# A four-layer graph network at its edges: the relational layer split in two passes, with last-edge gathers left out

## The diff under test

`relate` becomes two passes. The first keeps the projected source messages (`keep["src"]`) and the loop product (`keep["dst"]`) in SBUF; the second is `aggregate`, which the attention layers already used, with the comparisons stored by layer 0 (`sel`) and sums that cross tiles repaired at the tile's ends, so every edge has the whole sum. The factor deg^-0.5 is worked out with the keys and multiplied into `coef`. `hold_ix`, the carried comparisons and the last-edge gathers go; layer 2's attention runs with `whole=True`, which leaves two holds out. A GpSimd memset (256 words a partition) stands behind each gather or scatter in the keys, in `relate` and in the outputs. The first pass and the outputs are unrolled, with rings of 7 and 8. In `aggregate` half of the end-row transfers move to the sync queue, and the sigmoid runs two blocks behind instead of one.

```diff
 # keys: scatters of the first map, degree, coef
             for c in range(T):
                 eng.indirect_dma_start(out=t["maps"], ...
+                if c:
+                    eng.wait_ge(s_idle, c)
+                nc.gpsimd.memset(IDLE[:, :], 0.0).then_inc(s_idle, 1)
...
+            done(v.scalar_tensor_tensor(deg, HL[:, :], 1.0, FO[:, :], ALU.add, ALU.subtract))
+            done(v.tensor_scalar(half, deg, -0.5, None, ALU.mult))
+            done(v.tensor_scalar(root.bitcast(I32), deg.bitcast(I32), -0.5, 1597463007.0, ALU.mult, ALU.add))
+            for step in range(3):
...
-                v.tensor_scalar(k["coef"][:, bass.ds(b * J, J), :], PC[:, 0:J * BASES].rearrange("p (j b) -> p j b", j=J), 1.0, None, ALU.mult).then_inc(s_loop, 1)
+                v.tensor_tensor(k["coef"][:, bass.ds(b * J, J), :], PC[:, 0:J * BASES].rearrange("p (j b) -> p j b", j=J),
+                                NORM[:, bass.ds(b * J, J), :].to_broadcast([P, J, BASES]), ALU.mult).then_inc(s_loop, 1)
 # aggregate
+            eng.wait_ge(s_part, BANKS)
+            end_sums(eng, range(J // 2))            # on the sync queue
             stream(eng, (load, 0), *([(store_sel, 2)] if first else []), (store, 3))
...
-            stream(eng, (messages, 0))
+            if weighted:
+                stream(eng, (messages, 0))
...
+                    v.scalar_tensor_tensor(A[:, g, :, :], PS[g][:, :, :], 0.0, A[:, g, :, :], ALU.max, ALU.add).then_inc(s_next, 1)
...
-            stream(eng, (widen, 0), *([(squash, 1)] if sigmoid else []))
+            stream(eng, (widen, 0), *([(squash, 2)] if sigmoid else []))
 # relate, new
+        def _(eng):                                   # gpsimd
+            for b in range(BLOCKS):
+                g = b % RING
+                eng.wait_ge(s_load[g], uses(b) * 32)
+                for j in range(J):
+                    m = b * J + j
+                    if b:
+                        eng.wait_ge(s_over[j], 16 * b)
+                    eng.indirect_dma_start(out=A[:, g, SRC, j, :], out_offset=None, in_=t[f"d{r}"], ...
+                    if m:
+                        eng.wait_ge(s_idle, m)
+                    nc.gpsimd.memset(IDLE[:, :], 0.0).then_inc(s_idle, 1)
...
+            def mix(b):                               # vector
+                for base, j in ((base, j) for half in range(0, J, 2) for base in range(1, BASES) for j in (half, half + 1)):
...
+                    v.scalar_tensor_tensor(keep["src"][:, m, :], PB[j][:, base, :], k["coef"][:, m, base:base + 1], keep["src"][:, m, :],
+                                           ALU.mult, ALU.add).then_inc(s_mix, 1)
+            for n in range(BLOCKS + 3):
+                if n <= BLOCKS:
...
+                    mo.turn(eng, lambda m: A[:, n % RING, m // J, m % J, :], n, BLOCKS - 1)
+                if 0 <= n - 3:
+                    residual(n - 3)
+                    mix(n - 3)
...
+            def loop(b):                              # scalar
+                eng.wait_ge(s_mm, b * 2 + 2)
+                nc.scalar.activation(keep["dst"][:, b * J:(b + 1) * J, :], PM[DST][:, :, :], ACT.Copy).then_inc(s_loop, 1)
+            def base(b):
...
+                    nc.scalar.activation(keep["src"][:, m, :], PB[j][:, 0, :], ACT.Copy, scale=k["coef"][:, m, 0:1]).then_inc(s_base, 1)
 # edge_messages
+                wait(eng, s_out[g], (b // GE) * (16 * J))
+                carry_waits(eng, w)
+                eng.dma_start(A[:, g, DST, :, :], block_rows(t[f"d{r}"], b)).then_inc(s_dst[g], 16)
...
                     gather(b, g, MAP, SRC, j, s_over[g])
-                    gather(b, g, HOLD, DST, j, s_hold[g])
 # edge_outputs
+    RING, BANKS = 8, 2
...
-                wait(eng, s_ix, b + 1)
-                wait(eng, s_out_in, b + 1)
...
+                    if m:
+                        eng.wait_ge(s_idle, m)
+                    nc.gpsimd.memset(IDLE[:, :], 0.0).then_inc(s_idle, 1)
 # layers
+def layer1_at_edges(nc, w, k, t):
+    with ExitStack() as ctx:
+        keep = held(nc, ctx, "layer1", C)
+        relate(nc, w, k, t, 3, keep)
+        aggregate(nc, w, k, t, 3, "relate", 1, keep, None, None, False, False)
...
-        attend(nc, w, k, 4, HEADS, keep, wm, ws, False)
+        attend(nc, w, k, 4, HEADS, keep, wm, ws, True)
```

More of the change, by code:

```diff
@@ new lines, in _ @@
+            deg, half, root = (DEG[:, n, :] for n in range(3))
+            done(v.scalar_tensor_tensor(deg, HL[:, :], 1.0, FO[:, :], ALU.add, ALU.subtract))
+            done(v.tensor_scalar(half, deg, -0.5, None, ALU.mult))
+            done(v.tensor_scalar(root.bitcast(I32), deg.bitcast(I32), -0.5, 1597463007.0, ALU.mult, ALU.add))
+            for step in range(3):
+                done(v.tensor_tensor(HV[:, :], root, root, ALU.mult))
+                done(v.tensor_tensor(HV[:, :], HV[:, :], half, ALU.mult))
+                last = v.scalar_tensor_tensor(root, HV[:, :], 1.5, root, ALU.add, ALU.mult)
+                if step < 2:
+                    done(last)
@@ L411, in _ @@
+            last.then_inc(s_shape, 1)
+            eng.wait_ge(s_pe, 14)
+            done(v.tensor_copy(NORM[:, :, 0], PS[:, 384:384 + T]))
             done(v.tensor_scalar(f["dst_ix"][:, 0:T], k["dst_col"][:, :], float(N - 1), None, ALU.min))
@@ L1114, in apply_scalar @@
                                       scale=self.rstd[:, g, n:n + 1]).then_inc(self.s_normed[side], 1)
[L1117 to L1156, removed]
 class Moments:
@@ L1632, in aggregate, with end_sums @@
         sel_rows = lambda b: t["sel"][bass.ds(number(b) * P, P), :]
-        ON_ACT = 13 if H == 1 else 0
+        ON_ACT = 13 if weighted and H == 1 else 0
+        MADE = BLOCKS if weighted else 0
         in_bank = lambda n: range(n * J, min(n * J + J, BLOCKS))
+        s_rows_in = sem("rows_in")
+        def end_sums(eng, tiles):
+            for j in tiles:
+                for s in range(2):
+                    eng.dma_start(ENDT[j:T:J, s, :], PART[2 * j + s:2 * j + s + 1, 0:BLOCKS, :]).then_inc(s_endt, 16)
         @block.sync
@@ L1740, in _ @@
                         last.then_inc(s_own_act, 1)
+                if n == BANKS - 1:
+                    if weighted:
+                        eng.wait_ge(s_ms, BLOCKS)
+                    for s, row in enumerate((0, P - 1)):
+                        eng.dma_start(ENDT[:, 2 + s:3 + s, :], keep["src"][row:row + 1, :, 0:C]).then_inc(s_rows_in, 16)
                 eng.wait_ge(s_part_pe, n + 1)
@@ L1743, in _ @@
             eng.wait_ge(s_part, BANKS)
[L1744 to L1749, removed]
+            end_sums(eng, range(J // 2, J))
             eng.wait_ge(s_new, 1)
@@ L1824, in relate @@
[L1824 to L1830, removed]
@@ L1831, in relate @@
-        block = ctx.enter_context(nc.Block())
+        IDLE, s_idle = sb("idle", [P, 256]), sem("idle")
+        mo = Moments(nc, ctx, pre + "mo", w, SHORT, 2 * J)
+        PT = [ps(f"pt{s}", [P, J, C]) for s in range(2)]
+        PM = [ps(f"pm{s}", [P, J, C]) for s in range(2)]
+        PB = [ps(f"pb{j}", [P, BASES, C]) for j in range(J)]
+        s_tp, s_ht, s_mm, s_next, s_loop, s_basis, s_base, s_mix = (sem(n) for n in "tp ht mm next loop basis base mix".split())
+        s_normed = [sem(f"normed_{side}") for side in ("src", "dst")]
@@ new lines, in relate, with there @@
+        s_load, s_out = ([sem(f"{n}{g}") for g in range(RING)] for n in ("load", "out"))
+        s_over = [sem(f"over{j}") for j in range(J)]
+        block = ctx.enter_context(nc.Block())
+        cols = lambda j: slice(j * C, (j + 1) * C)
+        uses = lambda b: b // RING + 1
+        mixed = lambda b, base, j: (b * J // 2 + j // 2) * 2 * (BASES - 1) + (base - 1) * 2 + j % 2 + 1
+        def there(eng, b):
+            for j in range(J):
+                eng.wait_ge(s_over[j], 16 * (b + 1))
+            eng.wait_ge(s_load[b % RING], uses(b) * 32)
@@ L1854, in _, with load @@
-            stream(eng, (load, 0), (store, 4))
-            for g in range(GE):
-                eng.wait_ge(s_out[g], 32 * ROUNDS_E)
+            def load(b):
+                g = b % RING
+                if b >= RING:
+                    eng.wait_ge(s_out[g], (uses(b) - 1) * 16)
+                    eng.wait_ge(s_normed[DST], b - RING + 1)
+                for side, table in ((SRC, f"s{r}"), (DST, f"d{r}")):
+                    eng.dma_start(A[:, g, side, :, :], block_rows(t[table], b)).then_inc(s_load[g], 16)
@@ L1858, in _ @@
+            for b in range(RING):
+                load(b)
+            for b in range(BLOCKS):
+                eng.wait_ge(s_next, b + 1)
+                eng.dma_start(block_rows(t[f"s{r + 1}"], b), A[:, b % RING, SRC, :, :]).then_inc(s_out[b % RING], 16)
+                if b and b - 1 + RING < BLOCKS:
+                    load(b - 1 + RING)
+            for g in range(RING):
+                eng.wait_ge(s_out[g], 16 * len(range(g, BLOCKS, RING)))
         @block.gpsimd
         def _(eng):
-            def mean(b, g):
-                wait(eng, s_deg, b + 1)
```

(166 more changed lines are left out.)

236 lines of the change are left out of this document (68 added, 168 removed).

## The computation

```python
# x (50000, 128); 12,500 edges sorted by dst; every layer is x + f(relu(layernorm(x)))
deg = jnp.maximum(segment_sum(ones, dst, 50000), 1.0)
deg_isqrt = deg ** (-0.5)
x = x + L0(h, edges)        # three attention layers with a sigmoid
# L1, relational:
loop_message = h @ loop_weight
hb = einsum('ni,bio->bno', h, basis_weights)            # 4 bases
msg = sum_b coefficients[rel_type][:, b, None] * hb[b][src]
node_repr = segment_sum(msg, dst) * deg_isqrt[:, None] + loop_message
x = x + relu(node_repr)
x = x + L2(h, edges)        # attention, 8 heads
# L3: h[src], |h[dst] - h[src]| -> W_edge, segment_sum, count, W_lin
x = x + L3(h, edges)
```

## The kernel as it stood

| what | value |
|---|---|
| time, median of 3 | 3954.9 us |
| the profiled execution | 3923.35 us, span 3921.4 us |
| busy: TensorE, VectorE, ScalarE, GpSimd | 2263.7, 2282.0, 1610.7, 2157.8 us |
| first key scatters of GpSimd | 57.4 to 186.1 us |
| relational layer, its 25 residual additions | 2275.5 to 2614.4 us |
| layer 2: attention's "hold" passes | 2874.61 to 2883.16 us, 2922.49 to about 2930.3 us |
| layer 2: aggregation, first to last work | 2944.72 to 3055.5 us |
| message stage, its 25 combining additions | 3088.0 to 3703.0 us |
| output stage, its scatters | 3758.5 to 3910.0 us |

### Its profile

How to read it: one execution, slowest core, us unless ns; L and a number is a source line. 1 busy time by engine, 2 the same in 40 slices (tenths; PEclk the granted TensorE clock), 3 DMA queues, 4 the chain that set the end, 5 groups by cost and what they waited for, 6 DMA issues and landing times. The chain is left out here.

```text
span 3921.4 us, 53964 instructions
## 1 busy us (share of the span) xinstructions
PE 2263.7 (58%) x12833; PEld 1777.4 (45%) x12833; DVE 2282.0 (58%) x8009; ACT 1610.7 (41%) x3565; POOL 2157.8 (55%) x2121
## 2 busy tenths in 40 slices
PE   1035899999898565465565567754526443344333
PEld 1023676676677554364464444434425332233222
DVE  4154999999898785334345378866575333333233
ACT  0005999999997573223323322324411222122100
POOL 3618765575564332581185255546500588888755
PEclk9998999999999786577577588887756666666665
DMA  2140122332231454651663733333304333333253
GB/s 64 27 181 20 44 90 87 100 103 87 87 92 39 133 157 116 161 139 42 186 174 87 203 95 99 87 98 81 90 16 118 109 74 64 75 74 65 51 145 117
DMA packets 569029, 380.48 MB, mean 97 GB/s; under 512 B 51389, under 2 KB 511942, under 8 KB 568386
## 3 DMA queue, kind: packets, MB, share of 16 engines
q1 hardware_dynamic: 510050, 329.99, 28.7%
q0 software_dynamic: 56000, 46.29, 6.4%
q10 hardware_dynamic: 2720, 1.23, 0.2%
HBM read 249.08 MB, written 153.32 MB: 103 GB/s over the span
## 5 line engine op out<-in xcount | busy, mean ns | idle before, releaser
L1309 POOL DMA_INDIRECT p_a<-t_d,k_map_ix x300 | 309.1, 1030 | 291.3 <-DMA p_a<-t_d 241.1
L807 POOL TENSOR_TENSOR a_rs<-a_ve,w_neg_half 128x16 f32<-128x16 f32 x113 | 330.1, 2922 | 241.7 <-DVE a_ve L743 227.7
L833 ACT ACTIVATE a_nr<-a_xb,a_nm,a_rs 128x128 f32<-128x128 f32 x882 | 369.9, 487 | 26.1 <-POOL a_nm L809 26.1
L2064 POOL DMA_INDIRECT e_a<-t_d,e_ix x200 | 210.4, 1052 | 277.1 <-DMA e_a<-t_s 219.2
L895 PE MATMUL a_ps<-w_ident,a_nr 128*128 128x128 f32 x1568 | 245.6, 280 | 128.8 <-DVE a_xb L754 47.3
L903 PE MATMUL a_ps<-a_ht,w_aug 128*128 128x512 f32 x588 | 312.7, 616 | 2.4 <-DVE a_ht L710 2.4
L895 PEld LDWEIGHTS a_ps<-w_ident,a_nr 128*128 128x128 f32 x1568 | 179.9, 143 | 277.0 <-issue 244.5
L1431 PE MATMUL p_pm<-w_aug,p_ht 128*128 128x130 f32 (+1 forms) x1600 | 277.1, 343 | 7.6 <-ACT p_ht L1392 3.8
L710 DVE TENSOR_TENSOR a_ht<-a_ps,a_ht 128x512 f32<-128x512 f32 x294 | 201.5, 686 | 134.7 <-ACT a_ps L848 111.0
L1431 PEld LDWEIGHTS p_pm<-w_aug,p_ht 128*128 128x128 f32 x1600 | 261.4, 250 | 21.4 <-ACT p_ht L1392 11.9
L1789 PE MATMUL c_pq<-layer_src,c_sel 128*128 (+1 forms) x800 | 194.3, 420 | 124.7 <-ACT c_sel L1760 72.2
(11 more groups left out here) (358 smaller groups left out, 6449.0 us busy)
## 6 DMA issues: line engine op xcount, KB each, us to landing
t_s<-p_a SPq DMA_DIRECT2D x100, 256.0 KB
c_a<-t_d SPq DMA_DIRECT2D x100, 256.0 KB
t_d<-c_a SPq DMA_DIRECT2D x100, 256.0 KB
a_xa<-in_x SPq DMA_DIRECT2D x98, 256.0 KB
out<-a_xb SPq DMA_DIRECT2D x98, 256.0 KB, 2.0
p_a<-t_s SPq DMA_DIRECT2D x75, 256.0 KB
p_a<-t_d SPq DMA_DIRECT2D x75, 256.0 KB
t_acc<-q_zt SPq DMA_DIRECT2D x3, 2171.5 KB
```

Source lines behind the costliest of these rows:

```text
L807: nc.gpsimd.tensor_tensor(RS[:, z, :], VE[:, z, :], w["neg_half"][:, None, 0:J].to_broadcast([P, LNS, J]), ALU.pow).then_inc(s_rstd.sem, 1)
L833: last = nc.scalar.activation(NR[k][:, T.at(NORM[k], 2), cols(j)], normed_rows(T, k)[:, cols(j)], ACT.Identity, bias=NM[:, T.at(1, SHORT), ...
L1309: eng.indirect_dma_start(out=A[:, g, SRC, j, :], out_offset=None, in_=t[f"d{r}"], in_offset=bass.IndirectOffsetOnAxis(ap=k["map_ix"][:, b ...
L2064: eng.indirect_dma_start(out=A[:, g, side, j, :], out_offset=None, in_=t[f"d{r}"], in_offset=bass.IndirectOffsetOnAxis(ap=IX[:, g, what, j ...
```

## Timing with the edit

The edit saved 6.9% of the run time.

The changed kernel takes 3681.48 us (median of four runs, 3666.61 to 3688.39) against 3953.85 us of the kernel before on the same chip: a ratio of 0.9306, 95% interval 0.9276 to 0.9336, or 272 us less. The prediction was 3765 us with a range of 3690 to 3845 us. The profiled execution after took 3684.87 us. That of before (3923.35 us) was 30.5 us quicker than its median, so the two traces differ by 238.2 us and not by 272 us; which stage holds the rest isn't shown.

What follows compares the result with a forecast made beforehand. GpSimd was taken to pace the message stage and VectorE the relational layer. The terms summed as 3955 - 125 - 16 - 15 - 20 - 25 + 7 = 3761, rounded to 3765 us, range 3690 to 3845 us.

Steps and rivals of the forecast that it cites:

- Message stage, forecast -125 us: Last layer's message stage: GpSimd sets the pace; dropping four last-edge gathers a block saves about 134 us, taken as 125 us.
- The forecast took off some 9 us: Message stage: 125 us taken instead of about 134 us, since accumulating scatters wait for the one before to land.
- Layer 2's attention, forecast -16 us for its two "hold" passes: Layer 2's attention: two hold passes of 8.5 and 7.8 us leave a serial VectorE chain, about 16 us saved.
- The degree chain in the keys costs about 7 us: Keys: the added degree chain costs about 7 us, the only added time in the forecast's sum.
- priced as a risk: Slow case only: each GpSimd clear adds about 1 us to 300 scatters and gathers.
- Relational layer, forecast -15 us: VectorE-bound first pass at 10.5 to 11 us a block, some 270 us, plus second pass about 108 us; about 15 us less.
- forecast -20 us from a deeper ring: Output stage: scatters need 100 x 1.28 us but take some 152 us; the deeper ring returns about 20 us.
- its exception: Output stage: the about 20 us return, unless the clears stretch each scatter.
- Splitting the end-row transfers ... and squashing one block later should return some 25 us: Four aggregations: end-row transfers over two queues and squashing one block later together return some 25 us.
- The slow case named beside the forecast, about 4020 us: Clears add about 1 us each, two-pass layer costs 50 us more, half the message gain goes; slower given 0.05.

## Looking back

### Why the prediction was right in its direction and wrong in its size

The changed kernel takes 3681.48 us instead of 3953.85 us, 272 us less. The forecast was 3765 us, some 190 us less, and its range ended at 3690 us. The main cause is the one foreseen, the last-edge gathers of the message stage (125 us). Two gains beside it were missed or far too small, in the keys and in the relational layer (50 us each), and two expected ones hardly came. The traces of the two kernels differ by 238.2 us; where the other 34 us of the medians lie isn't shown.

- **Message stage, forecast -125 us: right in its cost and size.** GpSimd issues gathers and scatters there with hardly a gap, a gather every 1.35 us with its issue, so 100 gathers fewer are 135 us at most. The traces show -125.4 us (693.8 to 568.4 us). With four gathers a block put back (by the source's map, as that of the last edges is gone) the kernel took 3804.64 us, 123 us more, at 25.4 us a block instead of 20.5 us. The forecast took off some 9 us because the accumulating scatters, which now follow each other more closely, would wait for one another. They hardly did: GpSimd's idle time before them is issue alone. The stage did give back somewhat less than the gathers' own time, but for a reason that isn't known, so that this part came out is luck. The Trainium skill, "DMA: Bandwidth & Descriptors", section "Issuing engines are not separate DMA queues", says that DMAs of all issuing engines run on the same 16 engines, so that another issuer saves only the time of issuing, usually a small one. The trace agrees: with the own rows loaded by SyncE, GpSimd's 1.35 us a gather is what went. Here it wasn't small, as GpSimd set the stage's pace.

- **Layer 2's attention, forecast -16 us for its two "hold" passes (steps that copy the value of a node's last edge to its other edges): right, by the traces alone.** Attention and aggregation together went from 197.2 to 176.9 us. The stretch with the first hold went from 42.5 to 33.2 us, that with the second, up to the repaired end rows, from 70.9 to 58.8 us. Some 4 to 5 us of the latter are the end-row transfers over two queues, which saved as much in layer 0, where no hold went.

- **"The degree chain in the keys costs about 7 us": this step failed.** The chain that works out deg^-0.5 does cost that (the first key scatter starts at 64.7 instead of 57.4 us), but the clears, a short GpSimd memset behind each scatter, were only priced as a risk. Before, scatters issued end to end, 1.28 us apart, kept the coefficient loop on the other engines standing for 18 us in a block that needs 4 us: VectorE's `k_coef` started 18.5 us after the matmul it waits for. With clears between the scatters the keys' end came 44.2 us earlier in the traces. The clears alone, put into the kernel before, took it from 3942.7 to 3886.32 us; without them the changed kernel took 60 us longer (3741.75 us). The sign was in the trace of before, as an 85 us gap between the key scatters and the local chain and a `k_coef` wait of 103.8 us in all. What the scatters hold isn't settled. The trace shows that TensorE's signal came late: its semaphore rose 18.3 us behind the matmul. SyncE slowed too, with 1.40 us for a register move that takes 0.029 us in the changed kernel, while VectorE's instructions between two such waits kept their length. And one such wait lies behind the last scatter (it ended at 187.08 us; `k_coef` started at 197.94 us, after 7 us of waiting), so it is not something that GpSimd holds only while it issues.

- **Relational layer, forecast -15 us: the mechanism was right, the term mis-sized.** The layer went from 412.7 to 348.2 us, -64.5 us. The second pass was well sized (forecast 108 us, measured 107 us); the first was put at 10.5 to 11 us a block and took 7.07 us. VectorE sets its pace, 117.92 us busy of 120. The estimate left out three things. The half of the normalizing that VectorE did (four times 0.342 us a block) also went to ScalarE. Some 2 us a block of VectorE's idle time went with the one-pass order. And fused products alternating between two tiles overlap: twelve take 3.19 us, where three dependent ones took 1.12 us before. Only the last was tried alone: with the products in tile order, each waiting for its neighbour, they took 4.20 us and the block 8.02 instead of 7.01 us. The Trainium skill, "VectorE: DVE Perf Modes", section "The DRAIN you can't avoid", reports eight chained tensor copies that took as long with a semaphore behind each as with one behind the last. The same section says that a next operation which is not held starts earlier. All products here carry semaphores, and what counted was which one each waits for, which agrees with the second of these: 0.350 us a product behind its direct neighbour, 0.266 us behind the one before that. The clears are hardly a part of this gain: without them the kernel took 3688.58 us, and the layer 355.9 us.

- **Output stage, forecast -20 us from a deeper ring: failed.** It went from 172.9 to 169.9 us. The deeper ring and the clears together did remove the gaps between the scatters, but each clear adds 0.20 us to a scatter, 20 us in all, on the engine that ends last; the forecast had named such a stretch as its exception. Without the clears the gaps came back, the stage took 167.5 us and the kernel 3676.69 us, the same. So the deeper ring alone is worth some 5 us.

- **"Splitting the end-row transfers ... and squashing one block later should return some 25 us": failed, but for about 5 us in layer 2.** (Squashing is the sigmoid.) The gain of the transfers is visible (from near the start of layer 0's three attentions to the repaired end rows 53.3, 52.6 and 52.4 us instead of 57.3, 57.6 and 56.2 us), but the sums that follow start later or last longer by as much. Layer 0 as a whole, from its first gather of found rows to its last sum with x, took 923.1 and 926.4 us in two traces with the old aggregation, and 919.0 to 931.9 us in six with the new. Neither part was tried alone.

The slow case named beside the forecast, about 4020 us, doesn't follow from its own terms: 300 clears of 1 us, a layer 50 us longer and half of the message stage's gain lost come to about 4190 us. Measured, a clear cost 0.20 to 0.24 us a scatter.

Layer 2's projection, whose code the change doesn't touch, took 201.8 and 203.9 us in two traces with the old relational layer and 206.6 to 213.8 us in six with the new. Why is open, and wasn't tried.

### What to carry to other kernels

Where an engine issues gathers or scatters end to end, count its issue time as its work (here 1.35 us for a gather): rows that a plain load can bring belong on another queue. Look for loops on other engines that run beside such a train and are much slower there than after it; a short instruction on GpSimd between the scatters freed them here for 0.2 us each. In the keys, where another engine's work ended last, that paid (56 us); among the output scatters, which end last themselves, it didn't. In a row of fused VectorE products, let neighbours belong to different tiles (here 0.266 instead of 0.350 us each).

### What was not expected of the hardware

- A train of 100 indirect scatters, 1.28 us apart, stretched a loop on three other engines from 4 us a block (its first three blocks, and those from the eleventh on) to about 22 us, although little data moved (24 GB/s in all in 90 to 180 us). TensorE's semaphore rose up to 18 us late, and a register move of SyncE took 1.40 us instead of 0.029 us. A memset of 0.33 us behind each scatter, which makes them 1.47 to 1.52 us apart, ended that.
- Dependent neighbours on VectorE cost 0.350 us a product and independent ones 0.266 us, for the same 128x128 fused product.
